# The right tap of a depthwise convolution, on ScalarE instead of VectorE

### What does this kernel compute?

```
def _L1_ffn_ref(x, w1, conv_w, conv_b, w2):
    h = bit_linear(x, w1)                                   # 256 -> 1024, x and w1 quantized
    h = depthwise_conv1d(h.transpose(0, 2, 1), conv_w, conv_b)   # 3 taps along the tokens
    h = h.transpose(0, 2, 1)
    h = jax.nn.silu(h)
    return bit_linear(h, w2)                                # 1024 -> 256
...
h = h + _L1_attn_ref(_layernorm(h, axis=-1), ...)
h = h + _L1_ffn_ref(_layernorm(h, axis=-1), ...)
```

### Which lines change?

The right tap of each pair is no longer one VectorE multiplication but eight ScalarE activations (Copy with the weight as scale), one for each chunk. Chunks 0 to 2 follow the last middle tap, chunks 3 to 5 follow the move of the next pair's transposed tokens, and chunks 6 and 7 follow the move of the values in the next step. VectorE's scaling of the next pair waits until the chunks that it overwrites have been read, and its adding waits for all eight.

```diff
@@ -824,6 +824,13 @@
                     act.activation(chunk(yc, j), chunk(hs, j), ACT.Identity, bias=conv[:, 3, j:j + 1],
                                    scale=conv[:, 1, j:j + 1]).then_inc(F["conv_mid"], 1)
 
+            def right_tap(p, chunks):
+
+                wait(act, F["conv_added"], 2 * p)
+                for j in chunks:
+                    act.activation(chunk(taps[1], j)[:, :, 0:T - 1], chunk(hs, j)[:, :, 1:T], ACT.Copy,
+                                   scale=conv[:, 2, j:j + 1]).then_inc(F["right_made"], 1)
+
             def round_up(p):
 
                 act.wait_ge(BK["d"], read_after(order, "d", "spread2", p))
@@ -878,6 +885,8 @@
                     move_pt_h(s - 2, 0)
                     move_pt_g(s - 2, 0)
                     move_v(S, BK, s - 2)
+                if live(s, 5, PAIRS):
+                    right_tap(s - 5, range(6, 8))
                 if live(s, 6, PAIRS):
                     round_up(s - 6)
                 if live(s, 3, PAIRS):
@@ -921,10 +930,13 @@
                     norm1(s)
                 if live(s, 4, PAIRS):
                     middle_tap(s - 4, 3)
+                    right_tap(s - 4, range(0, 3))
                 if live(s, 1, PAIRS):
                     exp_scores(s - 1, 0)
                 if live(s, 0, PAIRS):
                     move_xt(s)
+                if live(s, 4, PAIRS):
+                    right_tap(s - 4, range(3, 6))
 
             steps(act, PAIRS, 6, body1)
 
@@ -1215,6 +1227,7 @@
                 dve.wait_ge(F["hidden_made"], len(GROUPS) * p + g + 1)
                 dve.wait_ge(BK["d"], read_after(order, "d", "spread1", p))
                 wait(dve, F["conv_mid"], HFC * (p - 1) + j1)
+                wait(dve, F["right_made"], HFC * (p - 1) + j1)
                 dve.tensor_tensor(
                     hs[:, g].rearrange("p b t r -> p r b t"),
                     banks[bank][:, 0:(j1 - j0) * 2 * TP].rearrange("p (j b t) -> p j b t", b=2, t=TP)[:, :, :, 0:T],
@@ -1228,12 +1241,6 @@
                     dve.wait_ge(BK[bank], read_after(order, bank, f"hidden{g}", p))
                 dve.tensor_tensor(taps[0][:, :, :, 1:T, :], hs[:, :, :, 0:T - 1, :], tap_weight(0), ALU.mult).then_inc(F["left_made"], 1)
 
-            def right_tap(p):
-
-                for g, bank in enumerate(HIDDEN_BANKS):
-                    dve.wait_ge(BK[bank], read_after(order, bank, f"hidden{g}", p))
-                dve.tensor_tensor(taps[1][:, :, :, 0:T - 1, :], hs[:, :, :, 1:T, :], tap_weight(2), ALU.mult).then_inc(F["right_made"], 1)
-
             def add_left(p):
 
                 dve.wait_ge(F["left_made"], p + 1)
@@ -1242,7 +1249,7 @@
 
             def add_right(p):
 
-                dve.wait_ge(F["right_made"], p + 1)
+                dve.wait_ge(F["right_made"], HFC * (p + 1))
                 dve.wait_ge(F["conv_added"], 2 * p + 1)
                 dve.tensor_tensor(tokens(yc, 0, T - 1), tokens(yc, 0, T - 1), tokens(taps[1], 0, T - 1),
                                   ALU.add).then_inc(F["conv_added"], 1)
@@ -1401,7 +1408,6 @@
                     z_diagonal(s - 6)
                 if live(s, 5, PAIRS):
                     left_tap(s - 5)
-                    right_tap(s - 5)
                 if live(s, 2, PAIRS):
                     row_max(s - 2, 0)
                 if live(s, 3, PAIRS):
```

### What does the profiler show before the change?

The page is one execution under the profiler, slowest core; times in us unless marked ns, Lnnn a source line. Parts: engine busy times, 40 slices in busy tenths (PEclk is TensorE's granted clock), DMA queues, the critical chain, the costliest instruction groups (busy, mean ns, idle before and its releaser), DMA issues.

```text
span 824.9 us, 20790 instructions
## 1 busy us (share of the span) xinstructions
PE 755.1 (92%) x7213; PEld 696.7 (84%) x7213; DVE 584.5 (71%) x1446; ACT 458.9 (56%) x1047; POOL 384.6 (47%) x521
## 2 busy tenths in 40 slices
PE   4999999999999957899998998999999999999665
PEld 3999999999999946899997988888888888888464
DVE  1467777777778743244322368999999999999884
ACT  1455555545555441222212567788888888887542
POOL 1434545455555541222215678566666666653000
PEclk9999999999999978899999899999999999999688
DMA  6325331000000302777720000000000000000000
GB/s 178 100 67 210 62 62 27 13 8 9 9 14 11 99 14 57 207 210 213 206 72 14 13 11 9 8 16 16 16 17 15 16 16 16 16 10 8 12 8 14
DMA packets 27440, 43.27 MB, mean 52 GB/s; under 512 B 10549, under 2 KB 21722, under 8 KB 26826
## 3 DMA queue, kind: packets, MB, share of 16 engines
q1 hardware_dynamic: 17930, 33.03, 14.3%
q0 software_dynamic: 5808, 5.63, 3.1%
q10 hardware_dynamic: 3600, 3.28, 1.2%
HBM read 34.04 MB, written 7.88 MB: 51 GB/s over the span
## 4 chain that ended last, share of the span: by engine, by line
PE 59%; DVE 22%; issue 10%; DMA 5%; ACT 2%; POOL 1%; SPq 1%; DVEq 0%; ACTq 0%; POOLq 0%
PE bank_h L1555 6%; PE bank_d L1555 5%; PE bank_f L1531 4%; PE bank_e L1531 4%; PE bank_b L1518 4%; PE bank_a L1507 4%; PE bank_e L1712 3%; PE bank_g L1540 3%; PE bank_c L1566 3%; PE bank_c L1724 3%; PE bank_f L1712 3%; PE bank_d L1724 3%; PE bank_c L1507 2%; DVE w L1266 2%; DVE diff L951 2%
## 5 line engine op out<-in xcount | busy, mean ns | idle before, releaser
L500 POOL TENSOR_TENSOR qbd<-qt,consts_f 128x560 f32<-128x560 f32 x128 | 164.2, 1288 | 169.8 <-PE bank_e L1531 89.9
L647 ACT ACTIVATE prob<-diff 112x345 f32<-112x345 f32 x128 | 62.4, 487 | 33.1 <-DVE diff L951 32.9
L1555 PE MATMUL bank_h<-values,pt 69*69 69x68 f32 x1024 | 75.5, 228 | 3.0 <-ACT pt L664 2.7
L1555 PEld LDWEIGHTS bank_h<-values,pt 69*69 69x69 f32 x1024 | 71.0, 144 | 4.0 <-ACT pt L653 3.4
L1531 PEld LDWEIGHTS bank_e<-kt,qbd 128*112 128x112 f32 x640 | 72.2, 180 | 1.2
L1555 PEld LDWEIGHTS bank_d<-values,pt 69*69 69x69 f32 x1024 | 70.5, 143 | 2.2
L1531 PEld LDWEIGHTS bank_f<-kt,qbd 128*112 128x112 f32 x640 | 72.3, 180 | 0.0
L1531 PE MATMUL bank_e<-kt,qbd 128*112 128x69 f32 x640 | 71.9, 260 | 0.0
L1531 PE MATMUL bank_f<-kt,qbd 128*112 128x69 f32 x640 | 71.8, 260 | 0.0
L1555 PE MATMUL bank_d<-values,pt 69*69 69x68 f32 x1024 | 71.8, 226 | 0.0
L653 ACT ACTIVATE pt<-bank_g 69x336 f32<-69x336 f32 x128 | 57.5, 449 | 21.3 <-PE bank_g L1540 18.8
(11 more groups left out here) (205 smaller groups left out, 1886.5 us busy)
## 6 DMA issues: line engine op xcount, KB each, us to landing
w<-in_w SPq DMA_DIRECT2D x25, 512.0 KB, 4.0
w<-in_w SPq DMA_DIRECT2D x1, 4096.0 KB, 14.0
patches<-in_patches SPq DMA_DIRECT2D x16, 222.0 KB, 2.6
expert_results<-prob ACTq DMA_DIRECT2D x25, 128.0 KB
expert_rows<-x SPq DMA_DIRECT2D x16, 138.0 KB
out<-h SPq DMA_DIRECT2D x16, 138.0 KB
f_raw<-in_f SPq DMA_DIRECT2D x2, 1024.0 KB, 8.3
wqkv<-in_wqkv SPq DMA_DIRECT2D x2, 768.0 KB
```

Of the source, the lines that this page charges most:

```text
L500: pool.tensor_tensor(qbd[u % 2][:], q.broadcast_to([128, NG, HPB, QG]), head_mask.unsqueeze(1).unsqueeze(3).broadcast_to([128, NG, HPB, QG ...
L647: act.activation(prob[u % 2][:], diff[u % 2][:], ACT.Exp, scale=DH ** -0.5).then_inc(S["prob_made"], 1)
L1555: ins = mm(heads_out[b][:, hd * (DH + 1):(hd + 1 + AHEAD) * (DH + 1)], pt[u % 2][:, i, :, :].rearrange("k g q -> k (g q)")[:, 0:T], values ...
```

### How long did it take before?

| | |
|---|---|
| time, median of 3 runs (lowest to highest) | 827.87 us (825.71 to 828.71) |
| the profiled execution: its time, its span | 826.7 us, 824.9 us |
| busy share of the span: PE, DVE, ACT, POOL | 92%, 71%, 56%, 47% |
| busy in 600 to 640 us: PE, DVE, ACT, POOL | 38.38, 39.82, 33.23, 25.69 us of 40 |
| the same in 760 to 825 us | 40.31, 47.24, 29.16, 3.60 us of 65 |
| start of the first middle tap in two steps that follow each other | 620.21 and 640.70 us |
| start of VectorE's gating (L1253) in them | 613.82 and 634.32 us |
| end of ScalarE's tanh (L854) in the second | 633.77 us |
| GpSimd, mean of one: spreading (L500), mixing (L591), L508, L509, L512, L515 | 1.54, 1.26, 0.19, 0.19, 0.71, 0.19 us |

### What was predicted before the run?

A loop through ScalarE and GpSimd was taken to bound each loaded step: 14.46 - 1.2 + 2.6, 4.5 and 1.5 make 21.9 us, 1.4 more. Times 12 steps that is 17 us; forecast 845 us, range 834 to 857.

### Faster or slower?

The edit hardly moved the run time (+0.41%).

The changed kernel takes 830.12 us (median of 20 runs, 827.13 to 833.9). The kernel before, run again beside it on the same chips, takes 825.9 us (median of 20, 824.23 to 830.18). The ratio is 1.0041, with a 95% interval of 1.0027 to 1.0054: slower, by about 3.4 us (the medians lie 4.2 us apart), and not by the 17 us that were forecast. The profiled execution took 831.09 us, its span is 829.3 us.

The account below looks back on a forecast made before the run.

Parts of the forecast that it names:

- the loop: Loaded steps: ScalarE's middle taps to query move, then GpSimd, second norm, next middle taps; 21.9 us, 1.4 more than before.
- VectorE's saved pass: Loaded steps: VectorE loses one pass of 1.28 us a step, about 1.2 where passes overlap, which turns into waiting.
- the price of the copies: ScalarE, each loaded step: eight small added activations cost about 2.6 us, at most 3.2.
- what the two vanished waits give back: ScalarE's 0.89 and 0.31 us waits for shifted scores vanish, VectorE coming earlier by its pass; 1.2 us come back.
- the part over GpSimd: From ScalarE's query move through GpSimd's spreading, mixing and reciprocal deviation to ScalarE's second norm: 4.5 us, kept as before.
- A second loop: Loaded steps: tanh to VectorE's gating and back to the scaling of the hidden values; grows by about 0.9 us.
- the last pairs: At the end of the convolution, each pair loses under 1 us, since right taps queue behind middle taps.
- the way to the other side: If GpSimd orders work otherwise and the gating wait is absorbed, step falls to TensorE's 19.7 us: 818 us; faster 0.06.

### Why was the prediction wrong?

The direction was right: the kernel is slower, by 0.41% (0.27 to 0.54%). The main cause is shown: in the loaded steps ScalarE's eight added activations lie in the loop that closes the step, while VectorE's saved pass is worth almost nothing there. Put back beside the eight activations it lengthened the step only from 20.92 to 21.08 us, and without a right tap on any engine the step was 20.44 us. The step grew from 20.50 to 20.92 us, 4.2 us over ten steps; with the change made in pairs 0 to 12 alone the kernel was slower by 0.66%, and with it in the last three alone faster by 0.21%. The size was far off: 845 us was forecast, with 834 as the lower bound, and 830.12 came.

- **Named rightly: the loop.** The prediction had the step closed by a loop from ScalarE's middle taps to its query move, over GpSimd's spreading, mixing and deviation, to the second norm and the next middle taps. In the changed kernel the three parts, 15.41 + 4.01 + 1.52, are the step of 20.94 us. With GpSimd's mixing cut to one column of 256 the step fell to 20.67 us. VectorE's saved pass turned into waiting, as forecast: 0.48, 0.47 and 0.34 us a step.
- **Right: the price of the copies.** Eight were put at 2.6 us; three before an exponential add 0.94 us, so eight add 2.5. The Trainium skill, "ScalarE: Activation LUTs", section "What ACT_TABLE_LOAD costs", says that each pointer operand adds about 93 ns and that activations back to back overlap by about 93 ns. The trace agrees: a middle tap with two pointers adds 0.40 us to a row of them, a right tap with one adds 0.31, and single durations are 0.50 and 0.41.
- **Mis-sized: what the two vanished waits give back.** ScalarE's two waits for VectorE's shifted scores were to vanish. The prediction took 0.89 + 0.31 = 1.2 us from the rows, which put the part from middle tap to query move at 15.9 us. It is 15.41: 2.5 were added, and about 1.55 came back. Each wait had also cost the 0.1 us by which neighbours overlap, and work behind the second exponential had started late with it: from its start to the next move it was 0.62 us and is now 0.50. The reason given, that VectorE comes earlier by its saved pass, was wrong in the main: with that pass put back beside the eight activations both waits were gone too, and the part was 15.55 us. ScalarE comes later by its own right taps.
- **Mis-sized: the part over GpSimd.** The prediction carried the 4.5 us from the query move over GpSimd to the second norm over unchanged. They became 4.0. GpSimd's first spreading took 1.86 us where VectorE's gating ran beside it for 0.85 us (634.76 against 634.32 to 635.61). There VectorE, busy without a gap, began the gating 0.55 us behind the end of the tanh (633.77). Now it has caught up and waits for the tanh, so the gating starts 0.87 us ahead of the end of the query move instead of 0.35. They run together for only 0.35 us (621.67 against 620.71 to 622.02), and the spreading takes 1.34 us. The Trainium skill, "SBUF — State Buffer", section "Who interferes with whom", says that a VectorE instruction with two SBUF inputs contends with a GpSimd instruction that reads SBUF; the trace agrees, with 0.72 us more for 0.85 us together and 0.20 for 0.35, against 1.14 alone.
- **Together** these two terms make the loop 20.94 and not 21.9 us, so the step grew by 0.42 and not by 1.4. Over twelve steps the forecast was 17 us; ten full ones gave 4.2. A second loop, over tanh and gating back to the scaling of the hidden values, was to grow by about 0.9 us, and that was right: from the first middle tap to the end of the tanh it is 14.50 us, 13.56 before.
- **Wrong sign: the last pairs.** The prediction had them lose under 1 us each, because right taps queue behind middle taps. With the change in the last three pairs alone the kernel was 0.21% faster (0.05 to 0.36%), 1.7 us. The pass that VectorE lost stood in its serial work ahead of the scaling of the gated values, for which ScalarE's rounding waited 2.5 to 2.8 us before; now the right taps fill that wait. That this makes up the 1.7 us is argued from the rows and not shown: the interval between the last two gatings was 13.16 us in the changed kernel and 13.22 in the one with the change in pairs 0 to 12 alone, where VectorE still made that right tap, and the output product ran at the high clock in both.
- **Wrong: the way to the other side.** It let the step fall to TensorE's 19.7 us of work. With no right tap on any engine the step stayed at 20.44 us. A loop shared in turn by TensorE (9.0 us without a break) and VectorE (11.3 us) closes it, and VectorE's pass stood outside of VectorE's part of it. That VectorE was busy for 39.82 of 40 us had made it look like the bound by itself; its own work in a row was only 0.06 us longer than that loop.

### What carries over to other kernels?

Taking an instruction off a full engine is worth no more than the distance to the next loop that doesn't hold it: write down every loop from one step to the next with its length, the second longest too, and see on which stretch of it each engine stands. Here VectorE's own work lay at 20.50 us and a loop shared with TensorE at 20.44, so a saving of 1.2 us was worth 0.06.

When work is moved onto an engine with idle time, sum the waits that vanish by the distance between starts, not by the idle time in the rows, and look which other instructions will run beside each other afterwards. A loaded pipeline and its emptying are two kernels: the change cost about 5.4 us in the one and gave about 1.7 back in the other, and making it for the last three pairs only was the fastest complete form that was run (825.17 us, ratio 0.9979).

### What was not expected of the hardware?

- **VectorE slows GpSimd without being slowed itself.** GpSimd's spreading (128x560, both inputs in SBUF) takes 1.14 us alone. Beside a VectorE pass of two SBUF inputs it took 1.86 us, while the pass kept its 1.29. Where VectorE made the right tap, two spreadings in a row took 3.23 us; with that pass gone they took 1.14 each, and with it put back beside ScalarE's copies 3.24. GpSimd thereby lost 16.0 us of busy time in a change that doesn't touch its program.
- **TensorE's clock in the emptying is worth as much as the change.** A product that takes 1.91 us at 2.4 GHz took 3.6 us where the granted clock was at its low level, 1.2 GHz. In the profiled kernel before, two more output products of the feed-forward fell into such a stretch than in the changed one, 3.4 us of a difference that the timed runs put at 1.7 in all. One pair of profiles alone would have given the emptying three times its weight.
